# Chunked delta rule: projection two batches ahead, inverse in four groups, spare products at a border

## The edit

- Projection, SiLU and squares run two batches ahead of the scores instead of one, in halves placed between turning and scoring; k, v and q have three buffers instead of two. All loops of the mix are written out.
- Work moves between engines: squares and most of the token normalisation from GpSimd and DVE to ScalarE; the residual from GpSimd to ScalarE; beta's last step and a dense copy of q to GpSimd. Square roots on ScalarE (with their table switches) become a bit-trick seed and a polynomial or Newton steps on DVE.
- The masks of the scores are folded with beta into `bp`; the score path on DVE has three operations a tile instead of four, and the recurrence one instead of two on the inverse.
- The inverse runs in four groups of four tiles (3 heads' halves become quarters: `LH` 3 instead of 6), from batch 3 on; the elimination goes from the last row up. 30 of its 60 steps are in the mix, 30 in chunks 0 to 8.
- Six products whose results nobody reads: four after the last score, two before the recurrence.
- The load of the first single-tile expert waits for the second transposed gather.

```diff
-QT, HS = 2, 2
+QT, HS = 4, 4
-INVERSE = {4: (0, 4), 5: (4, 8), 6: (8, 12), 7: (12, 15)}
+INVERSE = {3: (0, 6), 4: (6, 11), 5: (11, 18), 6: (18, 24), 7: (24, 30)}
+LATER = {0: (30, 34), 1: (34, 37), 2: (37, 40), 3: (40, 44), 4: (44, 49), 5: (49, 51), 6: (51, 55), 7: (55, 57), 8: (57, 60)}
...
+        def eliminate(math, eng, at):
+            q, k = at // (CH - 1), at % (CH - 1)
+            m = CH - 1 - k
+            n, x, w = lane_n[q], lane_m[q], CH - m
+            pr = prod[:, 0:m * LH * w].rearrange("p (j h i) -> p j h i", j=m, h=LH)
+            left = x[:, 0:m, :, m:CH]
...
             math.tensor_tensor(
-                pr, lane_n[:, m + 1:CH, :, m].unsqueeze(3).broadcast_to([128, rows, LH, w]),
-                lane_m[:, 0:w, :, m].rearrange("p j h -> p h j").unsqueeze(1).broadcast_to([128, rows, LH, w]),
-                ALU.mult).then_inc(done, 1)
+                pr, n[:, m, :, 0:m].rearrange("p h j -> p j h").unsqueeze(3).broadcast_to([128, m, LH, w]),
+                x[:, m, :, m:CH].unsqueeze(1).broadcast_to([128, m, LH, w]), ALU.mult).then_inc(inverted[q], 1)
+            eng.wait_ge(inverted[q], 2 * k + 1)
+            math.tensor_tensor(left, left, pr, ALU.subtract).then_inc(inverted[q], 1)
...
+        def inverse_root(chain, work, y, x):        # seed on the bits, three Newton steps, all on DVE
...
 # SyncE, end of the mix
-                        if b + 1 == B:
-                            sp.wait_ge(s_inv, ONE + 2 * (CH - 1))
+                        if b == 6:
+                            sp.wait_ge(inverted[0], 2 * (CH - 1))
                             for c in range(DEEP):
                                 load_inverse(sp, c)
...
 # GpSimd, mix
+                    for b in range(B):
+                        if b + 1 < B:
+                            betas(b + 1)
+                            dense_q(b + 1)
...
+                        for at in range(*INVERSE.get(b, (0, 0))):
+                            eliminate(nc.gpsimd, pool, at)
...
 # ScalarE, mix
-                        nc.scalar.activation(rnw[u][:, :, :], ssw[u][:, :, :], ACT.Sqrt, bias=eps_c[:, 0:1])\
-                            .then_inc(sn_done, 1)
+                        nc.scalar.activation(sqw[b % 2][:, :, 0:H, :], kvw[b % 3][:, :, :, 0:D], ACT.Square)
+                        nc.scalar.activation(sqw[b % 2][:, :, H:2 * H, :], qw[b % 3][:, :, :, :], ACT.Square)\
+                            .then_inc(sq_done, 1)
...
+                    for b in range(B):
+                        out_kqT(b, 0)
+                        if b + 2 < B:
+                            out_kvq(b + 2, 0)
+                        out_kqT(b, 1)
+                        if b + 3 < B:
+                            out_tT(b + 3)
+                        if b + 4 < B:
+                            tokens(b + 4)
+                        if b + 2 < B:
+                            out_kvq(b + 2, 1)
+                            squares(b + 2)
...
 # VectorE, mix
+                    def inverse_lengths(b):          # 9 chained operations on 128 x 48
...
                     for b in range(B):
-                        step(b, b % 2, b // 2, 2 if b + 2 < B else 1 if b + 1 < B else 0)
+                        if b:
+                            masked(b - 1, 1)
+                        if b + 1 < B:
+                            sums(b + 1)
+                        masked(b, 0)
+                        if b + 3 < B:
+                            low_t(b + 3)
+                        if b + 1 < B:
+                            norm(b + 1)
+                    masked(B - 1, 1)
...
 # TensorE, mix
-                    token_transposes(0, 0)
-                    pe.wait_ge(wq_low, ONE + 1)
-                    project(0, 0)
-                    token_transposes(1, 1)
-                    batch_steps(pe, step)
+                    token_transposes(0)
+                    token_transposes(1)
+                    pe.wait_ge(wq_low, 1)
+                    for b in range(2):
+                        for j in range(2):
+                            project(b, j)
+                    token_transposes(2)
+                    for b in range(B):
+                        turn_kq(b, 0)
+                        if b + 2 < B:
+                            project(b + 2, 0)
+                        turn_kq(b, 1)
+                        score(b, 0)
+                        if b + 3 < B:
+                            token_transposes(b + 3)
+                        if b + 2 < B:
+                            project(b + 2, 1)
+                        score(b, 1)
+                    pe.wait_ge(kv_out, NT)
+                    for k in range(4):
+                        nc.tensor.matmul(ps[:, 2, :], ident, cst[:, 0:512], start=True, stop=True)
...
 # SyncE, recurrence
-                    sp.wait_ge(end_n, 32)
-                    load_lanes(sp, last_n, 1, last_ld)
...
                     kv_q_in(2)
+                    sp.wait_ge(end_n, 32)
+                    load_lanes(sp, QT - 1)
                     inverse_in(2)
                     inverse_in(3)
...
 # GpSimd, recurrence
-                        for m in range(min(3 * c, CH - 1), min(3 * c + 3, CH - 1)):
-                            eliminate(pool, nc.gpsimd, last_n, last_m, m, last_inv, 0)
+                        for at in range(*LATER.get(c, (0, 0))):
+                            eliminate(nc.gpsimd, pool, at)
...
 # VectorE, recurrence
-                        nc.vector.tensor_tensor(mtc[v][:, :, :], mtc[v][:, :, :],
-                                                beta[:, c, :].unsqueeze(2).broadcast_to([128, H, CH]), ALU.mult)\
-                            .then_inc(m_beta, 1)
...
                             mb[u][:, :, :, :], mtc[v][:, :, :].unsqueeze(2).broadcast_to([128, H, 2, CH]),
-                            cst[:, MP0:MP0 + 2].unsqueeze(1).unsqueeze(3).broadcast_to([128, H, 2, CH]), ALU.mult)\
-                            .then_inc(mb_done, 1)
+                            bp[:, c, :, :].unsqueeze(3).broadcast_to([128, H, 2, CH]), ALU.mult).then_inc(mb_done, 1)
...
 # TensorE, recurrence
+                    for k in range(2):
+                        nc.tensor.matmul(ps[:, 4, :], ident, cst[:, 0:512], start=True, stop=True)
                     pe.wait_ge(zu, 1)
```

More of the change, by code:

```diff
@@ L100, in program @@
         tmpb = sb("tmpb", [128, NT])
-        eps_c = sb("eps_c", [128, 3])
-        beta = sb("beta", [128, NT, H])
+        drop = sb("drop", [128, NT])
+        root = [[sb(f"root{u}{v}", [128, NT]) for v in range(2)] for u in range(2)]
+        eps_c = sb("eps_c", [128, 1])
+        bp = sb("bp", [128, NT, H, 2])
         wo_sb = sb("wo_sb", [HC, 2, C])
@@ new lines, in inverse_root @@
+        def inverse_root(chain, work, y, x):
+            i32 = mybir.dt.int32
+            n = x.shape[1]
+            a, b = work[0][:, 0:n], work[1][:, 0:n]
+            chain(nc.vector.tensor_scalar(a.bitcast(i32), x.bitcast(i32), -0.5, SEED, ALU.mult, ALU.add))
+            for k in range(3):
+                chain(nc.vector.tensor_tensor(b, a, a, ALU.mult))
+                chain(nc.vector.scalar_tensor_tensor(b, x, -0.5, b, ALU.mult, ALU.mult))
+                last = nc.vector.scalar_tensor_tensor(y if k == 2 else a, b, 1.5, a, ALU.add, ALU.mult)
+                if k < 2:
+                    chain(last)
+            return last
@@ L253, in program @@
             kqT = [sbm(f"kqT{u}", [128, 3, 2, TP]) for u in range(2)]
[L254 to L261, removed]
+            part = [w_up[3][:, j, :].bitcast(f32).rearrange("p (h s i) -> p h s i", h=H, s=2) for j in range(2)]
@@ L262, in program @@
+            near = [sbm(f"near{u}", [128, 4 * H]) for u in range(2)]
+            half = sbm("half", [128, 2])
+            btan = [sbm(f"btan{u}", [128, 2, H]) for u in range(3)]
+            early_s = sbm("early_s", [1, 1])
+            t_ready, tT_filled, tT_high, tT_out = (sem("t_ready"), sem("tT_filled"),
+                                                            sem("tT_high"), sem("tT_out"))
+            wq_high, wq_low = sem("wq_high"), sem("wq_low")
             kv_done, qb_done, kv_out, qb_out = sem("kv_done"), sem("qb_done"), sem("kv_out"), sem("qb_out")
-            sn_done = sem("sn_done")
@@ L271, in program @@
+            st_kv, st_q = ([sem(f"{name}{u}") for u in range(3)] for name in ("st_kv", "st_q"))
             pads = sem("pads")
[L273 to L285, removed]
@@ L312, in step @@
[L312 to L322, removed]
@@ L339, in _ @@
                                 load_p(sp, c)
-                    sp.wait_ge(s_wo, ONE + 16)
+                        if b == 6:
+                            sp.wait_ge(inverted[0], 2 * (CH - 1))
+                            for c in range(DEEP):
+                                load_inverse(sp, c)
+                        store_scores(b, 1)
+                    sp.wait_ge(s_wo, 16)
+                    for u in range(3):
+                        sp.wait_ge(st_kv[u], 16 * len(range(u, B, 3)))
```

(111 more changed lines are left out.)

496 lines of the change are left out of this document (220 added, 276 removed).

## The program it belongs to

```python
t  = layernorm(x)                                  # over channels, eps 1e-6
q  = l2norm(heads(silu(t @ Wq)))                   # 12 heads of 16
k  = l2norm(heads(silu(t @ Wk)))
v  = heads(silu(t @ Wv))
beta = sigmoid(t @ Wb)
# for each chunk of 16 tokens, one after the other, S carried along:
T   = eye + where(strict, beta_i * (k_i . k_j), 0)     # 16 x 16, inverted
U   = solve_triangular(T, beta * (v - k @ S))
O   = q @ S + where(incl, q @ k.T, 0) @ U
S   = S + k.T @ U
x   = x + t + O @ Wo
x   = x + mixture_of_experts(layernorm(x))         # 8 experts, top 2
```

## Where the time went without the edit

| | us |
|---|---|
| time, median of 3 runs | 476.08 (469.41 to 477.55) |
| the profiled execution: its own time | 475.64 |
| its span in the trace | 473.9 |
| mean granted TensorE clock over the span | 0.809 of full |
| PE busy / DVE busy / ACT busy / POOL busy | 353.7 / 282.4 / 190.3 / 251.6 |
| DVE idle before the sums of squares (L540), waiting for POOL's squares | 31.2 |

### Its profile

One profiled execution on the slowest core, in us unless ns is written; L12 is line 12 of the kernel. 1 busy time (PEld: TensorE's weight loads), 2 busy tenths in 40 slices (PEclk: granted clock), 3 DMA queues, 4 the chain that ended last, 5 costly groups with the idle time before them and its releaser, 6 DMA issues. The chain is left out here.

```text
span 473.9 us, 19838 instructions
## 1 busy us (share of the span) xinstructions
PE 353.7 (75%) x8080; PEld 284.2 (60%) x8080; DVE 282.4 (60%) x627; ACT 190.3 (40%) x436; POOL 251.6 (53%) x309
## 2 busy tenths in 40 slices
PE   0568878786368789999983650289999999999960
PEld 0346555554246667777762540269988988888850
DVE  2636576688504447777765579634766666566450
ACT  3446575544222547777754540123231322322300
POOL 1342222789499963555550530434877766778351
PEclk9958797855555769999985555569999999999995
DMA  5013224325596227888740240331455565556431
GB/s 206 10 50 106 100 100 150 117 101 174 122 240 204 75 76 231 251 247 244 218 153 1 71 169 33 96 106 19 97 140 127 120 153 140 115 118 178 88 36 16
DMA packets 45544, 59.20 MB, mean 125 GB/s; under 512 B 13567, under 2 KB 39709, under 8 KB 45231
## 3 DMA queue, kind: packets, MB, share of 16 engines
q1 hardware_dynamic: 34609, 36.61, 24.3%
q0 software_dynamic: 10288, 20.06, 19.2%
q10 hardware_dynamic: 592, 1.77, 1.2%
HBM read 30.05 MB, written 16.45 MB: 98 GB/s over the span
## 5 line engine op out<-in xcount | busy, mean ns | idle before, releaser
L1689 POOL DMA_INDIRECT out<-yo,give x39 | 65.2, 1673 | 46.7 <-DMA out<-yo,give 24.9
L1549 PE MATMUL ps<-xs,w_up 128*128 128x256 f16 x384 | 57.9, 280 | 2.4 <-ACT hw L1619 1.7
L1673 POOL DMA_INDIRECT row<-d_x,take x39 | 39.7, 1019 | 36.1 <-POOLq L1236 24.5
L1608 ACT ACTIVATE xb<-xs 64x256 f16<-64x256 f16 (+1 forms) x23 | 8.8, 384 | 105.7 <-DVE xs L1630 105.7
L1549 PEld LDWEIGHTS ps<-xs,w_up 128*128 x384 | 37.7, 99 | 12.0 <-issue 4.0
L1658 DVE TENSOR_TENSOR hl<-hw,hh 128x512 f16<-128x512 f32 (+1 forms) x69 | 42.7, 619 | 2.4
L804 POOL TENSOR_SCALAR kx<-kvt,cst 128x192 f32<-128x192 f32 x32 | 29.2, 922 | 17.5 <-PE ps L1105 13.2
L1666 DVE TENSOR_SCALAR yo<-ps,slot_gate 128x192 f32<-128x192 f32 x39 | 14.8, 414 | 38.8 <-PE ps L1573 37.9
L1619 ACT ACTIVATE hw<-ps 128x512 f32<-128x512 f32 (+1 forms) x69 | 31.3, 514 | 6.0 <-PE ps L1549 6.0
L632 PE MATMUL ps<-wqh,tTh 96*128 96x384 f16 (+1 forms) x64 | 25.6, 399 | 9.1 <-DVE tTl L534 6.9
L1573 PE MATMUL ps<-pjh,hh 128*128 x192 | 31.8, 248 | 0.2
(11 more groups left out here) (251 smaller groups left out, 974.9 us busy)
## 6 DMA issues: line engine op xcount, KB each, us to landing
own_up<-w_up SPq DMA_DIRECT2D x28, 192.0 KB
pjs<-wproj POOLq DMA_DIRECT2D x7, 576.0 KB, 7.2
d_kv<-kvw SPq DMA_DIRECT2D x8, 384.0 KB, 2.5
d_pt<-w_up SPq DMA_DIRECT2D x16, 192.0 KB, 2.7
kvt<-d_kv SPq DMA_DIRECT2D x16, 192.0 KB, 4.0
pt<-d_pt SPq DMA_DIRECT2D x16, 192.0 KB, 3.0
x_sb<-wfc POOLq DMA_DIRECT2D x8, 384.0 KB, 5.7
fcs<-wfc POOLq DMA_DIRECT2D x6, 384.0 KB, 4.6
```

What stands on the lines that cost most here:

```text
L1549: last = nc.tensor.matmul(ps[:, NP * u + m // 2, (m % 2) * n:(m % 2 + 1) * n], w[k][:, m * 128:(m + 1) * 128], x, start=(k == 0), stop=(k ...
L1673: nc.gpsimd.indirect_dma_start(row[s % RB][:, half, :], None, d_x.rearrange("p t c -> (p t) c"), bass.IndirectOffsetOnAxis(ap=take[:, at:a ...
L1689: nc.gpsimd.indirect_dma_start(out, bass.IndirectOffsetOnAxis(ap=give[:, at:at + 1], axis=0), yo[s % YB][:, half, :], None, compute_op=ALU ...
```

## Measured

Run time went down by 2.6%.

The changed kernel takes 461.6 us (median of 4 runs, 459.26 to 464.14), the kernel before 474.67 us (4 runs, 469.41 to 477.55): a ratio of 0.974, with a 95% interval of 0.970 to 0.979. It is faster by 2.1 to 3.0%. The ratio is taken from the fast executions alone, so it is not quite the quotient of the two medians. The profiled execution of the changed kernel has a span of 457.6 us, against 473.9 before.

What follows compares the result with a forecast made beforehand. The prediction took the mix to be bound by a loop through all engines, not by one of them. It summed 476 - 21 (mix) - 12 (clock over the border) - 1 (lesser changes) = 442 us, with a range of 424 to 461.

Steps and rivals of the forecast that it cites:

- 21 for the mix: Mix: batches fall from 12.4 to about 9.5 us, 23 us less, of which the longer start takes back about 2.
- 12 for the border and the recurrence: Border and recurrence: 12 us counted for a clock kept up across the border, worth at most 22 us.
- 1 for the rest: Smaller inverse groups, one DVE operation less a chunk, later expert load in the last stage: 0 to 3 us, 1 counted.
- a loop through all engines: Mix before: lengths wait for projection, SiLU, GpSimd's squares and two table switches before the next batch; 12.4 us a batch.
- a longer start: Start of the mix: statistics by Newton steps on DVE and two projections first take back about 2 us.
- a clock kept up across the border: Recurrence: 27 us at full clock hold 4.5 chunks, 6.0 us each; worth at most 22 us, 12 counted.
- The prediction's own rival: Mix stays at 12.4 us a batch, longer start adds 4 us, clock stays 0.5 over the border: 480 us; no separate chance.
- a wait of 7.8 us for the load of the inverse: Border: the wait stands behind the expert loads and shrinks only partly; part of why 12 us, not 22, is counted.
- two lesser changes: One DVE operation less a chunk and the later expert load in the last stage; with smaller inverse groups 1 us.

## Afterwards

### Why the prediction was right in the mix and wrong on the sum

It forecast 442 us, from 424 to 461, as 476 less 21 for the mix, 12 for the border and the recurrence and 1 for the rest. The time is 461.6 us, 0.6 us above that range: faster, as forecast, but by 13 us and not by 34. In the traces the mix with its start gave 23.8 us, the stretch from there to the end of the recurrence took 10.9 back, and the rest gave 3.4. Below, "border" is the stretch from the last normalisation of q and k in the mix to DVE's first operation of the recurrence, and u is the operation that DVE does once a chunk, so that the time from u to u is the length of a chunk.

**The mix: right in mechanism and nearly in size.** The prediction read the mix before as a loop through all engines and said that working two batches ahead takes it off the path: 23 us less, and 2 back for a longer start. Measured: a batch went from 12.4 to 8.5 us, 27.2 us over seven batches, and the start got 3.4 us longer. This lead is the main cause that the kernel is faster. With the projection put back to one batch ahead, and all else of the change kept, a batch took 12.4 us again, DVE waited 36.7 us for the squares, and the kernel took 484.0 us (five runs, 476.8 to 485.9), slower than the kernel before by a ratio of 1.026. That run also corrects the reasons beside the main one: removed table switches and moved work, which the prediction counted as part of the gain, gave nothing on balance where the loop was on the path. A batch came out 1 us shorter than the 9.5 forecast; DVE, put at 8 to 9 us a batch, is busy 7.4. The granted clock followed: 1.00 from 38 to 74 us in the changed kernel, 0.78 from 50 to 74 us with the shorter lead.

**The clock over the border: the step that failed.** The prediction said that a clock kept up across the border is worth at most 22 us and counted 12, without naming anything in the change that would keep it up. Nothing did. The clock was down before the border, at 0.50 from 86 to 98 us, in the last batches of the mix, where no projection is left to do. It was 0.50 from 118 to 128 us behind it, the first four chunks took 43.4 us, against 43.2 before, and the recurrence from its first to its last u took 4.4 us more instead of less. The six spare products, which could have kept the clock, raised it to 1.00 from 104 to 106 us, where TensorE did nothing, and to 0.74 from 111 to 118 us; without them the kernel took 460.4 us, no measurable difference. The prediction's own rival had the clock stay at 0.5 over the border, and in this half it was right.

What is slow there is in good part TensorE's idle time beside DMA traffic. In the first three chunks it was idle 9.1 of 36.3 us, 8.5 of them with no wait for another engine. With the loads of the first two experts cut to 16 columns each (3.5 MB less, and an output that isn't the reference's for these experts) it was idle 3.7 of 28.2 us, and the kernel took 453.2 us. Of the 8.1 us between the two, 5.4 are idle time and 2.7 the clock, which came back in the third chunk. The clock's part is not owed to the traffic alone: with the loads of the inverse moved behind the last stores, and full traffic, it came back as early and the three chunks took 31.8 us, but the fourth then took 2.2 us more. The idle pieces end 1.2 to 1.8 us after a DMA packet with instructions has landed, so the likeliest reading is that TensorE's own instructions came late, held up by the expert loads; no run changed the instructions alone. The prediction had read a wait of 7.8 us for the load of the inverse, behind the expert loads, and priced it as one wait that shrinks. It did shrink, to 5.6 us, but TensorE was not what waited for it.

**The border itself: not in the sum.** It grew from 13.2 to 18.3 us. The prediction only said that TensorE still idles there. Three things ended late together: eight DMA issues for the inverse on SyncE (6.0 us, with a store behind them that DVE awaited for 7.2 us), GpSimd's thirtieth elimination step at 103.6 us, and the four spare products at 103.9 us. When only SyncE's loads were moved, behind the last stores, the border got longer, 20.6 us; with only the spare products left out it was 18.1. When the loads were split over two other places, the last six steps moved into the first chunk and the spare products left out, it fell to 14.9 us and the kernel to 455.0 us. Which of these moves did it was not separated. That something would end late could be seen from the diff: a mix that ends 24 us earlier leaves GpSimd and SyncE the same work to finish by then, and halving the heads of a group doubles the DMAs of each chunk.

**Four groups: counted as a small gain, in truth a trade.** The prediction gave them and two lesser changes 1 us. With two groups put back the recurrence took 111.8 us instead of 116.0, but a batch of the mix 9.4 us instead of 8.5, and the kernel 457.8 us, a ratio of 0.969 to the kernel before where the changed kernel has 0.974, with intervals that overlap. The 4.4 us that the recurrence lost lie in one step of 10.4 us: GpSimd, which has elimination steps up to chunk 8 now instead of chunk 4, issues the load of expert 3 4.1 us after the u it follows, and ScalarE waits 4.5 us for it. In the five other kernels with four groups the lag and the wait go together: lags of 4.9, 4.8, 2.9, 2.8 and 0 us, waits of 5.2, 5.6, 4.1, 2.8 and 0.6 us; with two groups both are 0. No run took the late steps alone away, so this link is read from traces.

**The rest: the right direction, a larger size.** From the last u to the end 3.4 us went, not 1. In the trace the first transposes of gathered rows start 1.7 us after the last products for the gates have ended instead of 3.5, in line with the expert load that now waits for the gather. No run tested it.

### What to carry to other kernels

When engines stand idle in turn and none is near full, look for the loop and give it more lead before making any stage of it shorter: here the shorter stages were worth nothing until the lead was there. Before counting the gain of a stage that ends earlier, list what else must be finished at its end (queued DMA issues, a side computation, stores that a buffer waits for) and ask whether each has the time. Before counting on the clock, ask what keeps TensorE busy there: here filler before a stretch that starves raised the clock for a few microseconds, part of them while TensorE stood idle. And where an engine is idle with no wait to explain it, look at the packets with its instructions and at the traffic around them.

### What the runs showed of the hardware that wasn't expected

A GpSimd operation on 128x144 elements took 0.48 us in most places and 2.39 us in one, where it overlapped two DVE operations with two inputs in SBUF, back to back (timeline of the changed kernel):

```profile
181.10 0.94 DVE L918 SCALAR_TENSOR_TENSOR w_up<-x_sb,w_up 64x768 f16<-64x768 f32 x1
...
181.28 2.39 POOL L214 TENSOR_TENSOR last_m<-last_m,prod 128x144 f32<-128x144 f32 x1
...
181.97 1.34 DVE L920 SCALAR_TENSOR_TENSOR pjl<-pjs,pjh 128x1152 f16<-128x1152 f32 x1
```

It ends at 183.67 us, just after DVE's second operation at 183.31. Another, on 128x192 elements, took 2.45 us instead of 0.59 beside the same pair of operations (169.57 us). The Trainium skill, page "SBUF — State Buffer", section "SBUF: two separate sides", says that DVE operations with two SBUF inputs and GpSimd operations take a shared pair of ports as a lock, one blocking the other for a whole instruction; the trace agrees in both places. It makes elimination steps in chunks with expert work dearer than in the mix, where no operation of theirs took over 0.65 us: from 160 to 188 us five took 1.1 to 2.5 us, about 5.5 us more in all, which adds to GpSimd's lag above.

Issuing one of the small DMAs of the inverse took SyncE about 0.63 us whether it carried 48 KB, as before, or 24 KB, as after (medians 648 and 627 ns for those from the first lanes). Halving the size halved nothing.

TensorE's idle pieces in the recurrence that no wait explains, up to 5.3 us long (with the inverse in two groups; 4.3 in the changed kernel), all end 1.2 to 1.8 us after a 16 KB packet of the kind "instruction" has landed, 40 of 40 in eight kernels. With 3.5 MB of expert loads taken away the pieces of the first three chunks shrank from 8.5 us to 2.8.
